# Expert stages with the down product three blocks behind gate and up

### What does this kernel compute?

```python
def ffn(x_):                               # 4096 x 128
    idx = argmax(x_ @ router.T)            # one of 8 experts for each token
    h = silu(x_ @ gate[idx].T) * (x_ @ up[idx].T)      # 256 wide
    y = h @ down[idx].T
    ys = (silu(x_ @ w_gate_s.T) * (x_ @ w_up_s.T)) @ w_down_s.T
    return y + ys

x = x + 0.5 * ffn(layernorm(x))
x = x + attention(layernorm(x))            # circular convolutions and a decaying scan
x = x + 0.5 * ffn(layernorm(x))
```

### What was edited?

The order of the three engines' programs changes; what is computed stays. TensorE does gate and up of block b+2 ahead of down of block b-1, and turns the pair that begins with block b+5 after odd b; ahead of the loop it now turns three pairs and multiplies blocks 0 and 1. ScalarE copies the weights of block b+5 after silu of block b+2. VectorE multiplies block b+2 after copying out the result of block b-1, and copies the down weights of block b+3. From block 2 on, the down product waits for a result two blocks back to be copied out (which VectorE does after the product that it needs), and only the first two products of a stage signal on their own. The numbers of slots and banks stay.

```diff
--- before.py
+++ after.py
@@ -32,8 +32,10 @@
 PAIRS = NBL // 2
 LOADS = NBL // BU
 WR = 4
-AHEAD_UP = 3
-AHEAD_DOWN = 2
+READY_UP = 3
+AHEAD_UP = 5
+AHEAD_DOWN = 3
+AHEAD_PE = 2
 DUMP = N + E * P
 PADS_SP = 5
 EPS = 1e-05
@@ -469,7 +471,7 @@
                 wait_pos(act, blk_gu, f * NB)
                 act.wait_ge(experts_in, 16 * 2)
                 act.wait_ge(table_ready, f + 1)
-                for b in range(AHEAD_UP):
+                for b in range(READY_UP):
                     copy_up(b)
                 shared(f, *SHARED_PARTS[LATE - 1])
 
@@ -486,15 +488,18 @@
 
                 evac_pair(0)
                 silu(0)
+                evac_pair(1)
+                copy_up(READY_UP)
+                silu(1)
+                evac_pair(2)
+                copy_up(READY_UP + 1)
                 for b in range(NB):
-                    if b + 1 < NB:
-                        silu(b + 1)
-                    if b == 0:
-                        evac_pair(1)
+                    if b + AHEAD_PE < NB:
+                        silu(b + AHEAD_PE)
                     if b + AHEAD_UP < NB:
                         copy_up(b + AHEAD_UP)
-                    if b % 2 and b + 3 < NBL:
-                        evac_pair((b + 3) // 2)
+                    if b % 2 and b + 5 < NBL:
+                        evac_pair((b + 5) // 2)
 
             def first_ffn(k):
                 front(0, k)
@@ -739,19 +744,22 @@
             def experts(f):
                 def mul(b):
                     dve.wait_ge(blk_silu, f * NB + b + 1)
-                    nc.vector.tensor_tensor(eh[:, b % WR, :], eg[:, b % WR, :], bank[4 + b % WR][:, H:2 * H],
-                                            ALU.mult).then_inc(blk_mul, 1)
+                    done = nc.vector.tensor_tensor(eh[:, b % WR, :], eg[:, b % WR, :], bank[4 + b % WR][:, H:2 * H],
+                                                   ALU.mult)
+                    if b < 2:
+                        done.then_inc(blk_mul, 1)
 
                 def evac_y(b):
                     dve.wait_ge(blk_dn, f * NB + b + 1)
                     nc.vector.tensor_copy(ey[:, b, :], y_of(b)).then_inc(blk_y, 1)
 
                 mul(0)
+                mul(1)
                 for b in range(NB):
                     if b > 0:
                         evac_y(b - 1)
-                    if b + 1 < NB:
-                        mul(b + 1)
+                    if b + AHEAD_PE < NB:
+                        mul(b + AHEAD_PE)
                     if b + AHEAD_DOWN < NB:
                         copy_down(b + AHEAD_DOWN)
                 evac_y(NB - 1)
@@ -896,7 +904,11 @@
                     last.then_inc(blk_gu, 1)
 
                 def down_block(b):
-                    pe.wait_ge(blk_mul, f * NB + b + 1)
+
+                    if b < 2:
+                        pe.wait_ge(blk_mul, f * 2 + b + 1)
+                    else:
+                        pe.wait_ge(blk_y, f * NB + b - 1)
                     for h in range(HH):
                         last = nc.tensor.matmul(y_of(b), eh[:, b % WR, h * P:(h + 1) * P],
                                                 wdn[:, b % WR, h * C:(h + 1) * C],
@@ -909,15 +921,16 @@
                 pe.wait_ge(half_done, f * G + parts_done(LATE, down=True))
                 pe.wait_ge(mult_done, f * G * HH + parts_done(LATE, down=False))
                 gate_up_block(0)
+                turn_pair(1)
+                gate_up_block(1)
+                turn_pair(2)
                 for b in range(NB):
-                    if b + 1 < NB:
-                        gate_up_block(b + 1)
-                    if b == 0:
-                        turn_pair(1)
-                    else:
+                    if b + AHEAD_PE < NB:
+                        gate_up_block(b + AHEAD_PE)
+                    if b > 0:
                         down_block(b - 1)
-                    if b % 2 and b + 3 < NBL:
-                        turn_pair((b + 3) // 2)
+                    if b % 2 and b + 5 < NBL:
+                        turn_pair((b + 5) // 2)
                 down_block(NB - 1)
                 pe.wait_ge(blk_y, (f + 1) * NB)
```

### What did one profiled run look like?

The page is one execution under the profiler, slowest core; times in us unless marked ns, Lnnn a source line. Parts: engine busy times, 40 slices in busy tenths (PEclk is TensorE's granted clock), DMA queues, the critical chain, the costliest instruction groups (busy, mean ns, idle before and its releaser), DMA issues.

```text
span 326.4 us, 6436 instructions
## 1 busy us (share of the span) xinstructions
PE 262.2 (80%) x1788; PEld 213.6 (65%) x1788; DVE 185.3 (57%) x722; ACT 159.7 (49%) x374; POOL 184.7 (57%) x268
## 2 busy tenths in 40 slices
PE   0898995498988898995399889985988978999850
PEld 0566673267978798953286767752688968988540
DVE  3448651574454554537998998736644535546372
ACT  3545440035564665622698788420455636666200
POOL 4488877321655675751547888874226565666600
PEclk9999998599999999999857999996999997999996
DMA  7941111033333321118000111112323333211188
GB/s 198 367 178 43 41 47 55 32 102 61 105 94 94 93 71 42 41 42 241 18 0 26 35 34 37 41 50 66 84 70 100 85 93 88 65 40 39 48 250 265
DMA packets 34996, 28.42 MB, mean 87 GB/s; under 512 B 4784, under 2 KB 31792, under 8 KB 34704
## 3 DMA queue, kind: packets, MB, share of 16 engines
q1 hardware_dynamic: 25328, 16.06, 17.9%
q0 software_dynamic: 4544, 9.45, 8.7%
q10 hardware_dynamic: 5088, 2.50, 2.6%
HBM read 15.37 MB, written 12.62 MB: 86 GB/s over the span
## 4 chain that ended last, share of the span: by engine, by line
PE 51%; POOL 10%; another core or an unknown queue 8%; DVE 8%; issue 7%; ACT 6%; DMA 5%; SPq 1%; DVEq 1%; ACTq 0%; POOLq 0%
PE bank L893 22%; PE bank L816 9%; PE bank L901 8%; POOL dispatched L334 5%; PE bank L824 3%; PE bank L882 3%; DMA ey<-returned 3%; PE bank L841 2%; PE bank L802 2%; POOL scale_f L323 2%; ACT wgu L463 2%; DMA returned<-ey,token 1%; SPq L293 1%; DVE st_f L532 1%
## 5 line engine op out<-in xcount | busy, mean ns | idle before, releaser
L363 POOL DMA_INDIRECT returned<-ey,token x78 | 77.1, 988 | 52.1 <-DVE ey L747 36.5
L893 PE MATMUL bank<-xsT,wgu 128*128 128x128 f32 x624 | 86.0, 282 | 14.8 <-ACT xsT L479 6.1
L893 PEld LDWEIGHTS bank<-xsT,wgu 128*128 128x128 f32 x624 | 76.8, 194 | 19.7 <-ACT xsT L479 8.0
L334 POOL DMA_INDIRECT dispatched<-xn,slot x64 | 64.2, 1002 | 25.7 <-issue 17.3
L816 PE MATMUL bank<-xnT,gu 128*128 128x512 f32 x128 | 67.6, 658 | 1.3 <-DVE ey L747 0.9
L747 DVE COPY ey<-bank 128x128 f32<-128x128 f32 x78 | 22.6, 290 | 62.1 <-PE bank L901 51.3
L485 ACT ACTIVATE eg<-bank 128x256 f32<-128x256 f32 x78 | 29.9, 383 | 48.1 <-PE bank L893 40.8
L436 ACT ACTIVATE sg<-bank 128x512 f32<-128x512 f32 x32 | 19.0, 593 | 68.0 <-PE bank L816 33.8
L463 ACT ACTIVATE wgu<-gu 128x512 f32 x78 | 48.4, 625 | 3.4 <-issue 3.3
L901 PE MATMUL bank<-wdn,eh 128*128 128x128 f32 x312 | 48.3, 278 | 0.7 <-DVE eh L742 0.4
L901 PEld LDWEIGHTS bank<-wdn,eh 128*128 128x128 f32 x312 | 41.4, 194 | 1.4 <-DVE eh L742 0.9
(11 more groups left out here) (96 smaller groups left out, 299.5 us busy)
## 6 DMA issues: line engine op xcount, KB each, us to landing
xs<-dispatched SPq DMA_DIRECT2D x80, 66.0 KB, 1.9
ey<-returned SPq DMA_DIRECT2D x16, 256.0 KB, 5.2
gu<-in_gu SPq DMA_DIRECT2D x1, 2048.0 KB
out<-xres ACTq DMA_DIRECT2D x8, 256.0 KB, 4.7
returned<-ey,token POOLq DMA_INDIRECT x78
dn<-in_dn SPq DMA_DIRECT2D x1, 1024.0 KB
dispatched<-xn,slot POOLq DMA_INDIRECT x64
dispatched<-pads SPq DMA_DIRECT2D x10, 66.0 KB
```

The costliest lines, as they stand in the source:

```text
L334: nc.gpsimd.indirect_dma_start(dispatched[:, :], bass.IndirectOffsetOnAxis(slot[:, i:i + 1], 0), xn[:, i, :], None, bounds_check=last_row) ...
L363: nc.gpsimd.indirect_dma_start(returned[:, :], bass.IndirectOffsetOnAxis(token[:, b:b + 1], 0), ey[:, b, :], None, bounds_check=last_back) ...
L893: last = nc.tensor.matmul(bank[4 + b % WR][:, i * P:(i + 1) * P], wgu[:, b % WR, i * P:(i + 1) * P], xsT[:, b // 2 % 2, b % 2, :], start=T ...
```

### How long did it take before?

| what | value |
| --- | --- |
| median time of 3 runs | 329.26 us (328.14 to 329.72) |
| the profiled execution | 328.18 us, its span 326.4 us |
| first expert stage, first gate product to the last but few | 74.4 to 141 us: 66.6 us |
| second expert stage, the same | 237.1 to 301 us and some us more |
| PE busy share of the span | 80% |
| ACT, DVE, POOL busy shares | 49%, 57%, 57% |
| share of gate and up (L893) in the chain that ended last | 22% |
| share of the down product (L901) in it | 8% |
| granted TensorE clock, mean | 0.94 |

### Faster or slower?

Change in run time: +1.0%.

| | before | after |
| --- | --- | --- |
| median time | 329.49 us (324.07 to 332.24, 18 runs) | 330.89 us (328.46 to 331.97, 18 runs) |
| ratio to before | 1 | 1.0103, 95% interval 1.0063 to 1.0142 |
| the profiled execution, and its span | 328.18 us, 326.4 us | 329.77 us, 328.0 us |
| first stage: first gate product to the last result copied out | 67.6 us | 66.8 us |
| second stage, the same | 68.5 us | 67.1 us |

The ratios in this document leave disturbed runs out and are therefore not the quotients of the medians; that quotient is 1.004 here. By its ratio the change made the kernel about 1% slower, where 2% faster was predicted.

What follows compares the result with a forecast made beforehand. TensorE was taken to pace the two expert stages. About 9 us of its waits gone, less 2 us for the third pair and 1 us for late sends, gave 6 us off 329.26 us: 323.2 us, range 318.5 to 328.2 us.

Steps and rivals of the forecast that it cites:

- a later third pair: At a stage's opening, the third pair is turned ahead of block 2, before block 5's rows land: 1 us a stage charged.
- 1 us at the ends: At stage ends, GpSimd's sends come late when VectorE stands still and catch up slowly: another 1 us or so charged.
- The waits ahead of gate and up: TensorE's waits for turned rows and copied weights in both expert stages: about 9 of 11.2 us were to go.
- the 13 waits: TensorE's waits ahead of gate and up, 11.2 us together; all but two were called shorter than a block, about 1.5 us.
- TensorE as the pace of an expert stage: In both expert stages TensorE sets the pace, at about 1.5 us a block for 39 blocks in 66.6 us.
- The other side: Rival for the expert stages: deeper queue only moves waits to the down product, late third pair costs; about 331 us, slower 0.07.
- standstills of ScalarE and VectorE: In the expert stages both engines now and then stand still together for 2 to 3 us, which reaches TensorE through its short lead.

### Why was the prediction wrong?

**What it expected.** 323.2 us, by 9 us off TensorE's waits, less 2 us for a later third pair and 1 us at the ends. It came out at 330.89 us beside 329.49 us for the kernel before, slower by 1.03% (interval of the ratio 1.0063 to 1.0142).

**The waits ahead of gate and up: right.** They were to lose about 9 of 11.2 us. They fell to 1.0 us in the profile, with the weights copied one block and the rows turned a pair earlier. (One of the 13 waits, of 2.4 us, was longer than a block; the prediction counted two. Nothing hangs on it.)

**That TensorE would keep this: the step that failed.** The prediction took TensorE as the pace of an expert stage, so that what it no longer waits for would come off the stage. It did not come off. In place of the 11.2 us TensorE waits 4.1 and 7.3 us in the two stages at the down product, for results to be copied out. From its first gate product to the end of its last scattered send a stage takes 71.4 and 71.2 us in the profile, and it took 71.1 and 71.5 us before.

The main cause is that the sends hold a stage. GpSimd scatters 39 results a stage one after another, about 1 us each with 0.3 us between them, which fills some 50 of the 65 us from the first to the last; and while it sends, ScalarE and VectorE see TensorE's products late. GpSimd runs dry, the results come in a burst, and so on. In the first stage it waited 17.3 us for results before the change and 17.9 us after. Late copies are those that begin after the product's shown end although VectorE stands idle. With the sends left out of both kernels, they fell from 47.7 us in the two stages of the changed one to 2.9 us, and its stages, up to the last copy, from 66.8 and 67.1 us to 59.3 and 58.0 us; the kernel took 309.42 us with the change and 309.23 us without it. So the longer lead has little or nothing to give where results are seen at once, and where they are not, TensorE only runs further ahead: late copies grew from 32.6 to 47.7 us. Measured alone, with the old opening of a stage kept, the longer queue makes the kernel 0.5% faster (interval of the ratio 0.9905 to 0.9995), which is 1.7 us of 333.26 us in place of 9.

**The cost of the opening: right in kind, not in its way.** The prediction charged 1 us a stage for turning the third pair of blocks ahead of block 2, because its rows land late. In the profile of the changed kernel they are there in time, and with the new opening alone TensorE waits 0.72 us for them, in the second stage. The first send comes 1.7 and 0.3 us later after the first gate product of its stage than before; at the beginning of the first stage TensorE's granted clock was 0.50, and 1.00 in the second and in both stages before, so most of the 1.7 us goes with the clock (the first 8 products of a stage took 2.04 us there and 1.16 us in the second stage). The sum, 2.0 us, is what was charged, by chance. The prediction took it off a gain of 9 us; the gain that shows, a chain of sends that is 1.5 and 0.6 us shorter from the first to the last, only makes up for it.

**The loss of 1%.** The new opening (three pairs turned and four blocks multiplied ahead of the first down product), with the old short queue behind it, made the kernel 1.6% slower (1.0113 to 1.0206; the medians, 335.63 and 333.26 us, are 0.7% apart), and the longer queue alone gives back 0.5%; together that is 1.1%, and 1.03% was measured. So the loss goes with the new opening. By which way it arises is not shown. In the profiles of the kernels before and after, the 1.6 us between their spans lie outside the stages, 0.65 us ahead of the first and 1.25 us between the two. In the profile with only the new opening the first sends come 7.4 and 6.8 us after the first gate product of their stage, against 5.5 us before, 3.2 us in all, with a granted clock of 0.50 at the beginning of the first stage here too; another 3.0 us of the 6.8 us that its span is longer than that of before lie between the two stages, where the programs are the same. What the pass that multiplies no block and what TensorE's clock take of it was not told apart.

**The other side.** The prediction named standstills of ScalarE and VectorE that fill the stage, so that a deeper queue only moves the waits to the down product, with a late opening at 1 to 1.5 us a stage, at about 331 us, and gave slower a chance of 0.07. The course was that one, and the time fits in part by luck, as the opening did not cost 1 to 1.5 us in each stage. But it took the standstills for those engines' own. They are waits for TensorE's signals, and they vanish with the sends: nothing in the page of before names GpSimd there, since the wait is put down to TensorE, whose product by the modelled end is long done. A first hint stood in the profile of before all the same: GpSimd waited for VectorE ten times in the first stage, for up to 3.0 us, while VectorE waited for TensorE.

**What stays open.** How a send holds results back was not found. It is not the copies of down weights: with those of all but four blocks a stage left out, late copies stayed at 50.6 us in the two stages. The sends were left out whole, so their instructions on GpSimd and their transfers were not told apart. Whether the products were done and only their signals late, or the products themselves, the profile can't tell. The Trainium skill, "Perfetto Trace Analysis", section "Tensor Engine Instruction (MATMUL, LD_WEIGHTS)", says that the end shown for a matmul is an estimate and that its semaphore goes out after PSUM has acknowledged the writes. Without sends the trace agrees with the estimate: copies begin 0.04 us after the shown end.

### What carries over to other kernels?

When two engines resume within a few hundredths of a microsecond after standing idle past the shown end of TensorE's work, look for what else is in flight before giving TensorE a longer lead; leaving the suspect out once, in the kernel before as well as after, shows what holds the stage. Where a stage ends with a serial chain (here 39 scatters of about 1.3 us), a deeper software pipeline can pay for its opening at the start of that chain: try to keep the first result early, and to deepen the queue some blocks in, which here took 330.88 us against 335.63 us for the reverse. Count a wait as gained only when the engine behind it, down to the last in the chain, waits less.

### What was not expected of the hardware?

Scatters by GpSimd delay when TensorE's results are seen, by up to 4.3 us for one copy and 47.7 us in the two stages, and not at all (0.04 us a copy) when they are left out.

TensorE's clock differs at the same place of two profiles. In that of the kernel after, TensorE waits 4.83 us after the first stage, and its clock is at half, 1.2 GHz, when the next product begins; before, it waits 3.46 us and keeps 2.4 GHz. The same 16 matmuls take 3.78 us after and 2.05 us before, which is more than the 1.25 us that lie between the stages. The rows are of 154 to 157.7 us after and of 152.8 to 154.7 us before: the stretch and its length, busy time of PE, PEld, DVE, ACT and POOL with counts, granted clock, DMA share, GB/s.

```profile
154.00:157.70 3.70, 3.70 (x17) 3.70 (x18) 1.98 (x11) 2.78 (x7) 2.13 (x6) 0.50 0.85 216
```

```profile
152.80:154.70 1.90, 1.90 (x17) 1.90 (x18) 1.80 (x10) 0.98 (x3) 0.81 (x3) 1.00 1.09 306
```

That the change brings the lower clock is not shown. In the kernel before with the sends left out, TensorE waits only 1.85 us at this place, and the 16 matmuls take 2.94 us, at a granted clock of 0.66 from 145 to 148 us. These are single profiles, and how often that happens in the timed runs was not measured.
